# Attention and feed-forward layer on 8 cores: the transposes of x and v moved from TensorE matmuls to DMA transposes

### What is the reference?

```python
q = (x @ Wq + bq).reshape(b, s, 16, 64)      # x: (4, 4096, 1024)
k = (x @ Wk + bk).reshape(b, s, 2, 64)
v = (x @ Wv + bv).reshape(b, s, 2, 64)
# window of 256 keys around each row, softmax without scaling
scores = einsum('bgrsd,bgswd->bgrsw', qg, k_win)
out = einsum('bgrsw,bgswd->bgrsd', softmax(scores), v_win)
x = layernorm(x + out.reshape(b, s, 1024) @ Wo + bo)
# feed-forward; x_prev is x shifted by one row
xr = mu_r * x + (1 - mu_r) * x_prev
xk = mu_k * x + (1 - mu_k) * x_prev
r = sigmoid(xr @ W_r.T)
k_act = square(relu(xk @ W_k.T))
x = layernorm(x + r * (k_act @ W_v.T))
```

### What was edited?

Each row tile of x now goes from `x16t` to `xfm` by one DMA transpose (128 x 1024) on the SyncE queue, over three semaphores in rotation; it waits for its load of x and for all projections of the group before. The v pieces of a group go to `vt16` by one DMA transpose. v is stored one column to the left in `v16`. All engines wait for the last of these transfers when the attention stage starts. The projections, the loads of x and of the weights, and the other two stages keep their code.

```diff
+        atrs = [Chan(nc, ast, "aTR%d" % i) for i in range(3)]
+        xfm_war = None
...
-                for half in range(2 if astage >= 2 else 0):
...
-                            e.matmul(paT[:, par, ci * 128:ci * 128 + 128],
-                                     x16t[:, slot, jj, ch * 128:(ch + 1) * 128],
-                                     ident[:, :], start=True, stop=True) \
-                                .then_inc(aT.sem, 1)
-                        sch.emit("tensor", ft)
...
-                            if eng == "scalar":
-                                e.copy(dst, src_).then_inc(ech.sem, 1)
-                            else:
-                                e.tensor_copy(dst, src_).then_inc(ech.sem, 1)
...
+                trc = atrs[aT.n % 3]
+                vt = aT.post()
+                vtr = trc.post(16)
+                war = xfm_war if g >= 1 else None
+                def ftx(e, slot=slot, jj=jj, col0=col0, vdma=vdma, trc=trc, vtr=vtr,
+                        war=war):
+                    e.wait_ge(trc.sem, vtr - 16)
+                    wtok(e, vdma)
+                    if war is not None:
+                        wtok(e, *war)
+                    e.dma_start(xfm[:, :, col0:col0 + 128],
+                                x16t[:, slot, jj, :], transpose=True) \
+                        .then_inc(trc.sem, 16)
+                sch.emit("sync", ftx)
+                grp_tr.append(trc.tok())
...
+            xb_war[g + 2] = tuple(grp_tr)
+            ev_all = tuple(grp_tr)
+            xfm_war = (aP.tok(),)
...
+                        lo = 512 * g - 1
+                        s0 = 1 if g == 0 else 0
+                        e.scalar_tensor_tensor(
+                            dst16[:, lo + s0:512 * g + 511],
+                            paP[:, par, s0:512], bias[:, 0:1],
+                            kvmask[:, 512 * g + s0:512 * g + 512],
+                            ALU.add, ALU.mult).then_inc(aPeV.sem, 1)
...
-                    e.matmul(paV[:, vv % 2, 0:128],
-                             v16[:, 1 + 128 * k:129 + 128 * k],
-                             ident[:, :], start=True, stop=True).then_inc(aVT.sem, 1)
-                sch.emit("tensor", fvt)
...
-                    e.copy(vt16[:, k, :], paV[:, vv % 2, 0:128]).then_inc(aVTe.sem, 1)
-                sch.emit("scalar", fvte)
+                    e.dma_start(vt16[:, klo:khi + 1, :],
+                                v16[:, 128 * klo:128 * (khi + 1)],
+                                transpose=True).then_inc(aVT.sem, 16)
+                sch.emit("sync", fvt)
...
+            xfm_war = (aP.tok(),)
...
-        sch.emit("tensor", lambda e: wtok(e, v_maskq))
+        for _eng in ("tensor", "vector", "scalar", "gpsimd", "sync"):
+            sch.emit(_eng, lambda e: wtok(e, v_ident, v_maskq, aVT_final))
```

More of the change, by code:

```diff
@@ L159, in build_nc @@
         nc.sbuf_tensor("v16", [128, XP], BF16) as v16,
+        nc.sbuf_tensor("vbt", [128, 1, 1], BF16) as vbt,
         nc.sbuf_tensor("kvmask", [128, XP], BF16) as kvmask,
@@ L171, in build_nc @@
         aPeV = Chan(nc, ast, "aPeV")
-        aVT = Chan(nc, ast, "aVT")
+        aVT = Chan(nc, chst, "aVT")
         aVTe = Chan(nc, ast, "aVTe")
         gd_chans = []
+        atrs = [Chan(nc, ast, "aTR%d" % i) for i in range(3)]
+        xfm_war = None
         sch = Sched()
@@ L232, in load_xbatch, with f @@
             rows = min(512, XP - 512 * b)
[L233 to L238, removed]
+            ch = Chan(nc, chst, "gx%d" % b)
+            ch.post(16)
+            war = xb_war.get(b)
+            def f(e, b=b, rows=rows, ch=ch, war=war):
+                if war:
+                    wtok(e, *war)
+                e.dma_start(
+                    x16t[:, b % 2, 0:rows // 128, :],
+                    xpad.ap()[512 * b:512 * b + rows, :].rearrange(
+                        "(a p) n -> p a n", p=128)).then_inc(ch.sem, 16)
+            sch.emit("gpsimd", f)
+            xb_tok[b] = ch.tok()
         for g in range(NG if astage >= 1 else 0):
@@ L247, in build_nc @@
                                     win_.ap().rearrange("(c p) n -> p c n", p=128))
+            grp_tr = []
             for j, m in enumerate(tiles):
+                if astage < 2:
+                    continue
                 slot = (m // 4) % 2
@@ L252, in build_nc @@
                 col0 = 128 * j
-                for half in range(2 if astage >= 2 else 0):
[L254 to L264, removed]
-                            e.matmul(paT[:, par, ci * 128:ci * 128 + 128],
-                                     x16t[:, slot, jj, ch * 128:(ch + 1) * 128],
-                                     ident[:, :], start=True, stop=True) \
-                                .then_inc(aT.sem, 1)
-                        sch.emit("tensor", ft)
[L270 to L280, removed]
-                            if eng == "scalar":
-                                e.copy(dst, src_).then_inc(ech.sem, 1)
-                            else:
-                                e.tensor_copy(dst, src_).then_inc(ech.sem, 1)
-                        sch.emit(eng, fe)
-                    ev_toks.append(ech.tok())
@@ L287, in build_nc @@
+                sch.emit("sync", ftx)
+                grp_tr.append(trc.tok())
                 tp_after_tile[j] = aT.n
-            xb_war[g + 2] = aT.n
-            ev_all = (aTeS.tok(), aTeV.tok())
+            xb_war[g + 2] = tuple(grp_tr)
+            ev_all = tuple(grp_tr)
+            xfm_war = (aP.tok(),)
             for (name, wtile, vw, dst16, bias) in ((
@@ L317, in fkve @@
                     e.wait_ge(dC.sem, n_dC)
[L318 to L322, removed]
+                    if isk:
+                        e.scalar_tensor_tensor(
+                            dst16[:, 512 * g:512 * g + 512],
+                            paP[:, par, 0:512], bias[:, 0:1],
+                            kvmask[:, 512 * g:512 * g + 512],
+                            ALU.add, ALU.mult).then_inc(aPeV.sem, 1)
+                    else:
+                        lo = 512 * g - 1
+                        s0 = 1 if g == 0 else 0
+                        e.scalar_tensor_tensor(
+                            dst16[:, lo + s0:512 * g + 511],
+                            paP[:, par, s0:512], bias[:, 0:1],
+                            kvmask[:, 512 * g + s0:512 * g + 512],
+                            ALU.add, ALU.mult).then_inc(aPeV.sem, 1)
                     if isk:
@@ L340, in build_nc, with fvt @@
             kmax = min((512 * (g + 1) - 129) // 128, 18) if astage >= 4 else -1
[L341 to L344, removed]
-                    wtok(e, *vafter)
-                    if vv > 2:
-                        e.wait_ge(aVTe.sem, vv - 2)
-                    e.matmul(paV[:, vv % 2, 0:128],
-                             v16[:, 1 + 128 * k:129 + 128 * k],
-                             ident[:, :], start=True, stop=True).then_inc(aVT.sem, 1)
-                sch.emit("tensor", fvt)
-                vve = aVTe.post()
-                def fvte(e, k=k, vv=vv):
-                    e.wait_ge(aVT.sem, vv)
-                    e.copy(vt16[:, k, :], paV[:, vv % 2, 0:128]).then_inc(aVTe.sem, 1)
-                sch.emit("scalar", fvte)
-                vt_done += 1
+            if vt_done <= kmax:
+                klo, khi = vt_done, kmax
+                vv = aVT.post(16)
+                def fvt(e, klo=klo, khi=khi, vafter=tuple(v_after_v), vv=vv):
+                    e.wait_ge(aVT.sem, vv - 16)
+                    wtok(e, *vafter)
+                    e.dma_start(vt16[:, klo:khi + 1, :],
+                                v16[:, 128 * klo:128 * (khi + 1)],
+                                transpose=True).then_inc(aVT.sem, 16)
+                sch.emit("sync", fvt)
+                vt_done = kmax + 1
             ncols = 512 if g < 4 else 128
@@ L395, in build_nc @@
                 pe_toks[npr] = [ech.tok()]
+            xfm_war = (aP.tok(),)
+        aVT_final = aVT.tok()
         while wlate:
```

### What did one profiled run look like?

The page is one execution under the profiler, slowest core; times in us unless marked ns, Lnnn a source line. Parts: engine busy times, 40 slices in busy tenths (PEclk is TensorE's granted clock), DMA queues, the critical chain, the costliest instruction groups (busy, mean ns, idle before and its releaser), DMA issues. The chain is left out here.

```text
span 1106.9 us, 12610 instructions; the slowest of 8 cores (1097.1 to 1106.9 us)
## 1 busy us (share of the span) xinstructions
PE 645.0 (58%) x3077; PEld 251.0 (23%) x3077; DVE 326.1 (29%) x877; ACT 309.5 (28%) x885; POOL 21.4 (2%) x37
## 2 busy tenths in 40 slices
PE   0488888765665555565555656554096095194392
PEld 0133333311221111221111212211042042041141
DVE  0122322312222222122222221222514714615524
ACT  0112221253433333332343333330022122132122
POOL 2000000000000000000000000000000000000000
PEclk9996787756666566665666666656589599598697
DMA  9976350033242332323323223231220120201001
GB/s 126 145 119 93 61 76 1 5 77 62 63 75 59 76 62 51 74 63 58 74 65 61 64 62 77 57 81 39 48 48 38 46 41 40 68 17 57 20 1 76
DMA packets 145989, 67.16 MB, mean 61 GB/s; under 512 B 133760, under 2 KB 133888, under 8 KB 145920
## 3 DMA queue, kind: packets, MB, share of 16 engines
q1 hardware_dynamic: 133088, 40.41, 17.9%
q0 software_dynamic: 12832, 25.96, 13.2%
HBM read 43.01 MB, written 8.39 MB: 46 GB/s over the span
## 5 line engine op out<-in xcount | busy, mean ns | idle before, releaser
L497 ACT ACTIVATE p<-psc,konst 128x384 bf16<-128x384 f32 x272 | 155.5, 576 | 314.8 <-PE psc L485 303.8
L565 PE MATMUL po<-pt,vt 128*64 128x128 bf16 x408 | 63.5, 289 | 179.1 <-DMA pt<-p16n 179.1
L855 PE MATMUL pr<-w16r,xr 128*128 128x512 bf16 x256 | 63.0, 412 | 127.8 <-DVE xk L834 127.8
L479 PE MATMUL psc<-maskq,ident 128*128 128x384 bf16 x272 | 107.5, 429 | 34.0 <-ACT p L497 29.1
L602 PE MATMUL pwo<-w16o,ao 128*128 128x512 bf16 x272 | 99.3, 531 | 22.4 <-DVE ao L585 22.4
L585 DVE CAST ao<-po 128x512 bf16<-128x512 f32 x34 | 23.5, 692 | 208.7 <-PE po L570 208.7
L565 PEld LDWEIGHTS po<-pt,vt 128*64 128x64 bf16 x408 | 36.0, 141 | 215.1 <-issue 215.1
L265 PE MATMUL paT<-ident,x16t 128*128 128x128 bf16 x224 | 47.8, 247 | 51.2 <-DMA x16t<-xpad 42.1
L373 PE MATMUL paP<-xfm,w16q 128*128 128x512 bf16 (+1 forms) x320 | 68.2, 380 | 1.5 <-issue 1.2
L524 DVE TENSOR_SCALAR p16n<-p,rall 128x384 bf16<-128x384 bf16 x272 | 65.3, 310 | 0.2 <-issue 0.2
L570 PE MATMUL po<-pt,vt 128*64 128x128 bf16 x408 | 65.0, 293 | 0.0
(11 more groups left out here) (75 smaller groups left out, 592.8 us busy)
## 6 DMA issues: line engine op xcount, KB each, us to landing
x<-xpad POOLq DMA_DIRECT2D x17, 512.0 KB, 3.9
out<-out SPq DMA_DIRECT2D x16, 512.0 KB, 2.6
x16t<-xpad POOLq DMA_DIRECT2D x5, 1024.0 KB, 10.1
pt<-p16n SPq DMA_TRANSPOSE x136, 2.8
w16q<-wq POOLq DMA_DIRECT2D x1, 2048.0 KB, 30.7
w16o<-wo POOLq DMA_DIRECT2D x1, 2048.0 KB, 51.3
w16r<-wr POOLq DMA_DIRECT2D x1, 2048.0 KB, 22.1
w16kf<-wkf POOLq DMA_DIRECT2D x1, 2048.0 KB, 21.6
```

The lines of the kernel that those rows point to most:

```text
L479: e.matmul(psc[:, HH % 3, 0:WIN], ident[:, :], maskq[:, :], start=True, stop=False)
L497: e.activation(p16[:, tau % 2, h, :], psc[:, H % 3, 0:WIN], AF.Exp, bias=konst[:, 0:1], accum_out=sall[:, h:h + 1]).then_inc(bEX.sem, 1)
L565: last = e.matmul(po[0:64, slot * 128:(slot + 1) * 128], lhs, pt16[:, slot_a, c * 128:(c + 1) * 128], start=(c == 0), stop=(c == 2), tile_ ...
L855: last = e.matmul(pr[:, pru % 2, nh * 512:(nh + 1) * 512], xr16[:, kc, ts * 128:(ts + 1) * 128], w16r[:, kc, nh * 512:(nh + 1) * 512], sta ...
```

### How long did it take before?

| what | value |
|---|---|
| time, median of 2 runs | 1109.84 us (1102.86 to 1116.83) |
| profiled execution: its time; span of its slowest core | 1108.39 us; 1106.9 us |
| TensorE matmul busy | 645.0 us, 58% |
| VectorE busy | 326.1 us, 29% |
| ScalarE busy | 309.5 us, 28% |
| mean granted TensorE clock, by core | 0.72 to 0.73 |
| first matmul of the first stage | 42.1 us |
| first matmul of the attention stage | 219.0 us |
| DMA transposes of the attention stage | 136, 2.8 us from issue to landing |

### What happened to the run time?

Run time went down by 1.3%.

The changed kernel takes 1092.88 us (median of 11 runs, 1092.11 to 1116.56) where the kernel before takes 1107.58 us (median of 10 runs, 1102.86 to 1116.83): 14.7 us less. The ratio is 0.9865, with a 95% interval of 0.9841 to 0.989. In the highest run of the changed kernel one die was slower, at a lower clock; the ratio leaves it out.

What follows compares the result with a forecast made beforehand. TensorE was taken to bound the first stage once data is there; -75.4 + 46.6 (DMA transpose waits) + 1.5 (hand-overs) + 5 (full engines) + 2 (clock) = -20 us gave 1090 us, range 1076 to 1112 us.

Steps and rivals of the forecast that it cites:

- What leaves TensorE (75.4 us): First stage: x transposes 47.8 us, idle before them except first load 9.1, last eviction 6.7, v 4.0 plus 7.8 all go.
- 4.0 us busy and 7.8 us idle: First stage, TensorE: cost of the v transposes in the kernel before, forecast to leave its stream entirely.
- That TensorE idles through the DMA transposes of x: First stage: single-buffered xfm makes transfers wait for the previous group's last projection; five groups cost 46.6 us plus hand-overs.
- The first group (5 us for full DMA engines): First stage, first group: its DMA transposes find the engines full (share 1.06), so 5 us is added.
- 9.9 + 0.3 + 5 = 15.2 us: First group: six transposes 9.9 us (5 x 1.31 issue + 3.3 landing), hand-over 0.3 us, full engines 5 us.
- The later groups find the DMA engines free (share 0.00): First stage, groups after the first: DMA engines are free, so no extra time is added to their transposes.
- 3 x 9.9 + 7.2 + 4 x 0.3 = 38.1 us: Later groups' waits: six transposes take 9.9 us, four take 7.2 us, with some 0.3 us hand-over per group.
- The clock (2 us lost): First stage: clock is already at half when projections start, so idling there should lose little more; 2 us added.
- The rival, that idling would keep the clock at half through the projections (1135 us): First-stage projections: q matmuls take 114 us, 46 us more, about 1135 us; slower by over 2% has chance 0.09.

### Why was the prediction right, and which three terms were not?

The forecast was 1090 us (20 us less), the time came to 1092.9 us (14.7 us less): right in direction and within the range, but close only by luck, as two errors of opposite sign nearly cancel. The main cause of the gain is the v part. Moving only the transposes of x to DMA, with v left on TensorE, gave 1104.2 us against 1092.9 us with both moved: 11.3 us of the 14.7 us are v (9.5 us if each time is taken relative to the kernel before on its own chip). In the first stage it is all of the gain: the attention stage starts at 215.6 us before, at 215.4 us with x alone moved and at 201.9 us with both moved (medians over cores). The exchange for x is close to nil.

- **What leaves TensorE (75.4 us): right.** The rows of the x and v transposes are gone. The v part was forecast at 4.0 us busy and 7.8 us idle, 11.8 us; putting it back cost 9.5 to 11.3 us, and 13.5 us in the first stage alone. Why it pays in full: its DMA transpose runs under the q projections, and nothing needs the result before the attention stage.
- **That TensorE idles through the DMA transposes of x: right, its reason only in part.** The forecast put it down to the single buffer `xfm`: the transfers start after the last projection of the group before. They do, and TensorE idled 43.7 us in front of the four later groups. But with two buffers 32.7 us of that stayed, in the three groups with loads under way.
- **The first group (5 us for full DMA engines): mis-sized.** From first issue to first projection it took 24.0 us where 9.9 + 0.3 + 5 = 15.2 us were forecast. The load of the output-projection weights fills the same DMA engines: the first transpose landed after 17.4 us. With that load moved to the end of the list it took 12.4 us, and the first k projection started at 53.0 us instead of 65.0 us (medians over cores).
- **"The later groups find the DMA engines free (share 0.00)": the step that failed.** That share was read from the old timetable. In the new one a group's load of x and of weights is issued at 69.6 us, takes some 23 us and is still running when the next group's transposes start at 89.7 us; from 85 to 90 us the share is 1.14, from 89 to 101 us, with the transposes in it, 1.01. The later groups waited 43.7 us, the forecast was 3 x 9.9 + 7.2 + 4 x 0.3 = 38.1 us. Only the last group met free engines, with 7.9 us against 7.2 + 0.3. From 69 to 165 us the share is 0.95: the DMA engines now set the pace of these groups. The next load starts when a group's transposes end (69.6, 101.2 and 133.2 us), 23 us of load and the rest of the transposes fill the 32 us between, and TensorE's own 20 us of projections fit in with 11 to 12 us to spare. Two runs bear it out. Moving the weight load away from the first group sent its 12 us to the fourth group, where it stood behind another weight load (23.8 us of waiting instead of 12.4), and the time stayed at 1092.5 us. A second buffer for the transposed x gave 1080.9 us but hid only the last group's wait; in the others the earlier transposes took 21 us under the loads. What the waits would be with no weight loads in this stage is open.
- **The clock (2 us lost): wrong sign.** The projections fell from 68.2 + 17.9 + 14.6 = 100.7 us to 61.0 + 17.4 + 11.7 = 90.1 us, a gain of 10.6 us. I had seen that the clock is at half when a projection starts, before as after. I had not seen that on the profiled core it fell a second time in every group, after the pauses around the v transposes. Windows of the kernel before, around the v block at 101.3 to 102.5 us, and then of the changed kernel at the same point of its group (busy PE, PEld, DVE, ACT, POOL; PEclk; DMA share; GB/s):

```profile
100.00:101.00 1.00, 0.10 (x1) 0.00 (x0) 0.66 (x1) 0.00 (x0) 0.00 (x0) 1.00 1.22 158
101.00:102.00 1.00, 0.43 (x2) 0.20 (x2) 0.09 (x1) 0.35 (x2) 0.00 (x0) 1.00 1.03 135
102.00:103.00 1.00, 0.67 (x3) 0.33 (x4) 0.00 (x0) 0.68 (x3) 0.00 (x0) 0.85 1.27 131
103.00:104.00 1.00, 1.00 (x3) 0.29 (x2) 0.00 (x0) 0.00 (x0) 0.00 (x0) 0.50 0.78 104
104.00:105.00 1.00, 1.00 (x4) 0.43 (x3) 0.00 (x0) 0.00 (x0) 0.00 (x0) 0.50 1.48 158
105.00:106.00 1.00, 1.00 (x4) 0.29 (x3) 0.00 (x0) 0.00 (x0) 0.00 (x0) 0.50 0.72 104
```

```profile
106.00:107.00 1.00, 0.05 (x1) 0.02 (x1) 0.95 (x3) 0.00 (x0) 0.00 (x0) 1.00 1.11 195
107.00:108.00 1.00, 0.99 (x5) 0.49 (x6) 0.65 (x1) 0.00 (x0) 0.00 (x0) 1.00 1.12 195
108.00:109.00 1.00, 1.00 (x7) 0.44 (x5) 0.00 (x0) 0.00 (x0) 0.00 (x0) 1.00 1.17 147
```

  On the profiled cores this second fall stands in 5 of 5 groups before, in 2 of 5 with v alone put back on TensorE, and in none after. Over all eight cores it is 4 or 5 groups before, 1 or 2 with v alone put back, and none after. The q rows are 68.2, 63.9 and 61.0 us: about 1.44 us for each fall (7.2 / 5 and 2.9 / 2). The other 3.4 us of the 10.6 us lie in the k and v projections, where the clock came back sooner: 2.9 to 5.8 us after the start of k in the four later groups, 4.9 to 5.7 us before. Why the v block brings the fall in nearly every group with x on TensorE and in one or two with x by DMA is open, and so is what sets the moment of the return.

The sum for the first stage, on the profiled cores: -75.4 us removed, + 24.0 + 43.7 us of waits for x, -10.6 us in the projections, + 2.4 us more waiting of the q projections for evictions (3.9 against 1.5), + 3.2 us because x was there at 45.3 and not at 42.1 us: -12.7 us. The attention stage did start 11.9 us earlier (207.1 against 219.0). The forecast came close because 14.4 us of waits that I had not counted (8.8 us in the first group, 5.6 us in the others) and 12.6 us of clock, from 2 us lost to 10.6 us won, went opposite ways. That is luck.

The rival, that idling would keep the clock at half through the projections (1135 us), did not occur: after each of the four waits the clock is at half when the k projection starts and full again 3 to 6 us later. In the kernel before it is the same under the transposes: the clock fell at 85.6 us and was at half when k began at 93.8 us. Small matmuls set in those waits, each with a wait and an increment, left the q row at 61.0 us and the way from the first k projection to the attention stage at 137.0 us (136.7 us without them), so idling cost the projections no more clock than they did; they covered about half of each longer wait. The Trainium skill (TensorE: Matmul & The Clock Gate, Part 4: PE-mode transpose) says that the full clock does not engage for transposes in TensorE's transpose mode. No run here uses that mode. The old transposes were ordinary matmuls against an identity, and the clock fell all the same between 85 and 86 us while they ran.

What stays open besides: with x alone moved, the attention and feed-forward stages were 5 us shorter although their work is the same, so the share of each total that lies outside the first stage (2.6 us of the spans here) has no shown cause.

### What carries over to other kernels?

Move a transpose from TensorE to DMA where its result is needed much later: the v transposes, hidden under the q projections, gave 11.3 us, while the x transposes, on whose result the next projection waits, gave nothing in their stage. Before reading the DMA engines as free from the old timeline, place the loads in the new one: when the transposes' end is what releases the next load, the load's tail moves into the next transposes. Add up what the DMA engines have to move in a group: where that fills the group, neither a second buffer nor another order of the loads took the wait away here. Count the short pauses in TensorE's stream at the clock they cost, not only at their own length.

### What did the runs show of the hardware that was not expected?

- DMA transposes and loads that share the 16 engines slow both down: from 50 to 62 us together 89 GB/s at a share of 1.28, where the transposes alone then moved 184 GB/s and the loads alone moved 162 GB/s in the kernel before (45 to 50 us; from 50 to 62 us it was 140 GB/s, with a slow stretch of 62 GB/s from 54 to 58 us at the tail of a load, so a part of the slowness may be the load's own).
- A DMA transpose issued at 45.3 us behind a full load queue moved almost nothing before 50 us and landed after 17.4 us; the same transfer on free engines took 3.3 us.
- TensorE's clock falls to half under 128x128 matmuls that come 0.2 us apart (from 1.00 to 0.50 between 92 and 94 us, TensorE shown 85% to 100% busy), as it does when TensorE idles (at 93.7 us in the changed kernel).
- 36 such matmuls without waits or increments of their own took 2.2 us, with them 6.7 us.
- DMA transposes of 128 x 1024 issued 11 us earlier beside running loads ended no earlier: six issues took 21 us instead of 9 us, and TensorE's wait stayed at 11.4 us.
